# The bucket scatter of a graph network carries finished 128-column rows, and the edge loop gathers nothing

## The chip, the core and the metric

The kernel runs on one core of one Trainium2 chip. The metric is the device time of one execution in microseconds (us). The core has TensorE (PE in the rows; its weight loads are PEld), VectorE (DVE), ScalarE (ACT), GpSimd (POOL) and SyncE (SP), which issues DMAs; "DVEq" or "SPq" in a row is that engine's queue of instructions. SBUF is the memory on the chip, PSUM the accumulators that TensorE writes.

## The reference

Four layers of graph network run over 12,500 nodes with 128 features and 212,500 edges sorted by `dst`. Each is `x = x + layer(relu(layernorm(x)))`. The change is about the second, and about the end of the first, a two-step attention:

```
h = relu(layernorm(x))                       # x: after the first layer's log_softmax was added
e = concat([h[src], h[dst], edge_attr])      # 128 + 128 + 16 columns
m = silu(silu(e @ eW1 + eb1) @ eW2 + eb2)
agg = segment_sum(m, src)                    # by the unsorted end of the edge
x = x + h + silu(concat([h, agg]) @ nW1 + nb1) @ nW2 + nb2
```

## The kernel before

The kernel is one hand-ordered program of blocks; each block gives every engine its own list of instructions, with semaphore waits between them, and ends when all of its engines have ended. The stages in order: index tables; attention step 1 (4 heads) and 2 (1 head), each with one indirect DMA on GpSimd for 128 edges (L827); the edge network; its node update; three more aggregations with one gather for 128 edges (L714).

The edge network has two large stages.

**The bucket scatter** (blocks from L1752). Edges come sorted by `dst`, in 208 batches (`RB`) of 8 tiles (`HALF`) of 128 edges. The sum is by `src`, so every edge goes to the bucket of its `src`: 112 nodes (`BW`) a bucket, each bucket padded to whole tiles of 128 slots, 1776 tiles (`KT`) in all. For one batch VectorE compares the bucket numbers (`pick`, L1832), TensorE adds the one-hots into running counts in PSUM (L1954, L1958, `chains`), and VectorE reads the slot of each edge out of them (`select`, L1842 and L1844, then `number`, L1853). GpSimd then writes 128 records of 18 words (`RW`: 16 attributes, `dst`, place in the bucket) by an indirect DMA for each tile (L1971). Four record buffers are used in turn. Beside this, in steps given by `beside(n)`, the same engines do the log_softmax of the layer before ("soft": L1858, L1792, L1865, L373 for the statistics), the norm of `x` ("turn", ScalarE L403) and the products of `h` with the weights (L1928 to L1946): `tab_b` gets h @ eW1[0:128] + eb1, `tab` gets h @ eW1[128:256], both by node.

**The edge loop** (block from L2025) goes over the 1776 tiles in groups of 4 (`RQ`), 444 groups (`NQ`). SyncE loads the group's records (L2032) and four windows of `tab_b`, one bucket's 112 nodes each (L2035), at addresses it loads from a table. GpSimd gathers the rows of `tab` by `dst` (L2049). VectorE compares the place in the bucket to an iota (L2091), TensorE transposes that one-hot (L2117) and ScalarE copies it out (L2143). TensorE then makes z = gathered rows + window x one-hot (L2108, L2109), ScalarE takes silu (L2147), TensorE multiplies by eW2 (L2123), VectorE adds the bias (L2072), ScalarE takes silu (L2150), TensorE multiplies by the one-hot (L2131), and VectorE adds the four 112-column results into `F` at the bucket's address (L2082). Eight buffers (`LR`) are filled ahead. One step n of an engine's list works on groups n-4, n-2, n, n+2 and n+4, and the z of a group waits for three loads:

```
pe.wait_ge(turned_in.sem, turned_in.after(n + 1))
pe.wait_ge(win_in[s].sem, win_in[s].after((h + 1) * (16 * RQ)))
pe.wait_ge(got[s].sem, got[s].after((h + 1) * (16 * RQ)))
```

An unused slot of a record holds -1 as its place; `rec_d` is filled with such empty records during attention step 1 (L946, 37 DMAs).

## Time and profile before

| | |
|---|---|
| time, three runs | 15800.53, 15833.88, 15834.84 us (median 15833.88) |
| the profiled execution | span 15796.9 us from its first to its last instruction; what its run took outside the span is not listed, and by the three runs it is 4 to 38 us |
| busy share | GpSimd 72%, TensorE 48%, VectorE 42%, ScalarE 10% |
| bucket scatter | first and last scatter start at 4900.5 and 7017.3 us |
| edge loop | first and last gather start at 7031.6 and 9273.2 us |

The busy share is a mean over stages. What a stage is worth is read from the engine that has no gaps in it. "idle ... <-issue" on GpSimd is the pause between two of its DMAs, in which it waited for nothing that the profile shows. A row names line, engine, operation, output<-inputs.

### The profile page before, as it was taken

The numbers are of one execution on the slowest core, as the hardware profiler recorded it, in microseconds if no ns is written. First come the engines' busy times: TensorE is split into PE (matmuls) and PEld (weight loads), VectorE is DVE, ScalarE is ACT, GpSimd is POOL, SyncE is SP. The second block draws the span as 40 slices with busy tenths as digits, with TensorE's granted clock in tenths as the row PEclk, the third lists the DMA queues.
The fourth block names the chain that finished last, engine by engine and source line by source line (L and its number), as shares of the span: only waits on it lengthen the run. The fifth ranks groups of instructions, "written<-read, shape, count | busy, mean of one in ns | idle before, by whom it ended". The sixth has DMA issues, their size and how long they took to land. (4 is left out here: it accounts for less than half of the span.)

```text
span 15796.9 us, 167737 instructions
## 1 busy us (share of the span) xinstructions
PE 7551.0 (48%) x37264; PEld 5970.0 (38%) x37264; DVE 6568.2 (42%) x14422; ACT 1622.5 (10%) x4027; POOL 11420.8 (72%) x12019
## 2 busy tenths in 40 slices
PE   2333333333334344327777765555555555455555
PEld 2322232322222122117777753333343333334444
DVE  5555553555555433435555542222232222422222
ACT  4000000000001100003333320000000000100000
POOL 6777775777775777777777757777767777477776
PEclk5666666666655555559999975555555555555555
DMA  4333322222221111124444452222222222122222
GB/s 135 78 74 74 70 62 64 54 54 54 54 54 37 20 31 31 28 36 107 107 107 107 107 86 54 55 55 69 52 62 54 54 54 55 50 54 54 54 54 64
DMA packets 1273684, 998.10 MB, mean 63 GB/s; under 512 B 709963, under 2 KB 1095368, under 8 KB 1270878
## 3 DMA queue, kind: packets, MB, share of 16 engines
q0 software_dynamic: 384320, 685.84, 18.9%
q1 hardware_dynamic: 657222, 276.88, 6.8%
q10 hardware_dynamic: 231160, 24.66, 1.1%
q8 instruction: 327, 5.36, 0.1%
q14 instruction: 655, 5.37, 0.1%
HBM read 867.49 MB, written 132.36 MB: 63 GB/s over the span
## 5 line engine op out<-in xcount | busy, mean ns | idle before, releaser
L714 POOL DMA_INDIRECT wk<-tab,srcT x4903 | 4626.0, 943 | 1672.9 <-issue 1493.6
L744 PE MATMUL PS<-wk 128*128 128x128 f32 x9870 | 2534.3, 438 | 2840.9 <-DMA wk<-tab,srcT 2840.8
L827 POOL DMA_INDIRECT hs<-tab_g,srcT x3322 | 3145.9, 947 | 1019.5 <-issue 1003.0
L744 PEld LDWEIGHTS PS<-wk 128*128 128x128 f32 x9870 | 2173.6, 324 | 3455.5 <-DMA wk<-tab,srcT 3450.0
L777 DVE TENSOR_TENSOR F<-F,PS 128x512 f32 x1248 | 859.4, 689 | 4514.0 <-PE PS L744 4495.5
L2049 POOL DMA_INDIRECT wk<-tab,hs x1776 | 1677.6, 945 | 578.3 <-issue 539.3
L1971 POOL DMA_INDIRECT rec_d<-hs x1661 | 1608.5, 968 | 540.8 <-issue 505.2
L981 PE MATMUL PS<-wk,hs 128*128 128x128 f32 x6656 | 1272.2, 370 | 681.2 <-DVE hs L1014 652.1
L981 PEld LDWEIGHTS PS<-wk,hs 128*128 128x128 f32 x6656 | 1185.2, 276 | 769.9 <-issue 717.0
L1029 DVE TENSOR_TENSOR F<-F,PS 128x126 f32 x3328 | 950.5, 286 | 662.4 <-ACT hs L916 188.6
L1958 PE MATMUL PS<-hs 128*128 128x448 bf16 x416 | 224.6, 540 | 1281.3 <-DVE hs L1842 1281.3
L729 PE MATMUL PS<-wk 1*128 1x512 bf16 x1248 | 741.3, 594 | 130.2 <-DVE wk L653 130.1
L2108 PE MATMUL PS<-ident,wk 128*128 128x128 f32 x1776 | 503.8, 284 | 569.1 <-DMA wk<-tab,hs 563.2
L653 DVE TENSOR_TENSOR wk<-PS,locT 128x1024 f32<-128x1024 f32 x624 | 759.1, 1217 | 0.1
L965 PE MATMUL PS<-ident,wk 128*128 128x128 f32 (+1 forms) x104 | 45.1, 434 | 1408.7 <-ACT wk L906 1408.7
L2072 DVE TENSOR_TENSOR hs<-PS,wts 128x512 f32<-128x512 f32 x444 | 306.9, 691 | 935.6 <-PE PS L2131 891.8
L2109 PE MATMUL PS<-wk,hs 128*128 128x128 f32 x3552 | 630.4, 280 | 0.0
L1958 PEld LDWEIGHTS PS<-hs 128*128 128x128 bf16 x416 | 43.0, 103 | 1526.5 <-DVE hs L1842 1526.5
L2109 PEld LDWEIGHTS PS<-wk,hs 128*128 128x128 f32 x3552 | 561.1, 199 | 0.0
L965 PEld LDWEIGHTS PS<-ident,wk 128*128 128x128 f32 (+1 forms) x104 | 14.8, 142 | 1435.8 <-ACT wk L906 1435.8
L2082 DVE TENSOR_TENSOR F<-F,PS 128x112 f32 x1776 | 476.5, 268 | 183.4 <-DVE F L2082 8.3
L1014 DVE TENSOR_TENSOR hs<-hs,PS 128x1024 f32<-128x1024 f32 x416 | 496.2, 1213 | 66.7 <-PE PS L970 66.7
(424 smaller groups left out, 9874.7 us busy)
## 6 DMA issues: line engine op xcount, KB each, us to landing
hs<-tab_b SPq DMA_DIRECT2D x1776, 56.0 KB
st<-tab SPq DMA_DIRECT2D x6144, 0.5 KB
wk<-tab,srcT POOLq DMA_INDIRECT x4903
wk<-tab ACTq DMA_DIRECT2D x4096, 0.5 KB
hs<-tab_g,srcT POOLq DMA_INDIRECT x3322
wk<-tab,hs POOLq DMA_INDIRECT x1776
rec_d<-hs POOLq DMA_INDIRECT x1661, 2.1
rec_d<-wk SPq DMA_DIRECT2D x37, 432.0 KB
```

Of the source, the lines that this page charges most:

```text
L653: return v.tensor_tensor(dst, iota_ps[:, 0:w].unsqueeze(1).broadcast_to([P, HALF, w]), loc.unsqueeze(2).broadcast_to([P, HALF, w]), ALU.is ...
L714: pool.indirect_dma_start(gbuf[g % 4 * QUAD + u], None, table, bass.IndirectOffsetOnAxis(srcT[:, edges_of(k)], 0))\
L729: pe.matmul(bank(g % NBK), zeros[:, 0:P], zeros, start=True, stop=False, skip_group_check=True)
L744: last = pe.matmul(to, rows[u], onehot[j], start=False, stop=u == tiles_of(g) - 1, skip_group_check=True)
L777: v.tensor_tensor(cols, cols, bank(g % NBK), ALU.add).then_inc(added.sem, 1)
L827: pool.indirect_dma_start(gt[n % 2][:, j, :], None, table, bass.IndirectOffsetOnAxis(srcT[:, n * BT + j:n * BT + j + 1], 0)).then_inc(half ...
L981: last = pe.matmul(tile_of(in_bank(g), u), gt[s][:, j, 0:D], onehot[j % (2 * HALF)], start=True, stop=True)
L1029: v.tensor_tensor(cols, cols, in_bank(k // QUAD)[:, c + 1:c + P - 1], ALU.add).then_inc(added.sem, 1)
L1971: pool.indirect_dma_start(rec_d, bass.IndirectOffsetOnAxis(slot_i[r][:, j:j + 1], 0), tile_of(rec[r], j, RW), None).then_inc(scattered[r]. ...
L2049: pool.indirect_dma_start(tile_of(b_rows[s], u), None, tab, bass.IndirectOffsetOnAxis(comb[s].bitcast(I32)[:, c:c + 1], 0))\
L2108: pe.matmul(z, tile_of(b_rows[s], u), ident[:, :], is_transpose=True, start=True, stop=False)
L2109: last = pe.matmul(z, tile_of(a_win[s], u), tile_of(combT[d], u), start=False, stop=True)
```

## The change

1. Buckets hold 128 nodes (`BW = P`): 98 buckets, 1764 tiles, 441 groups. The record is now a row of 132 words (`RW`, 528 bytes): 128 finished columns, the place in the bucket as a float, and the same as bf16.
2. The softmax, the norm and the product with eW1[128:256] leave the scatter's block. They run in two passes in a block of their own ahead of it, which stores `tab_b` by node; the rest (h @ eW1[0:128] to `tab`, the node part `part_d`, adding to `x`) stays beside the scatter.
3. In the scatter, a batch now makes its rows: SyncE loads for each tile the window of `tab_b` at the tile's first `dst` (edges are sorted by `dst`) and spreads the batch's 1024 places over all partitions; VectorE turns these into one-hots by node with one 1024-column comparison; TensorE makes window x one-hot + attributes x weights, for 8 tiles; ScalarE copies the result to the record. Three buffers instead of four. GpSimd issues the same 1661 scatters, with 528 bytes a row instead of 72.
4. The edge loop has no gather. It reads the rows in order (L2196 of the changed kernel), the windows from `tab`. The one-hot by edge is one 512-column comparison on VectorE. The transposed one-hot is made without ScalarE: TensorE multiplies a column of places, broadcast, by a bf16 identity (a "product of positions", L2285), and VectorE compares that with the partition's number (L2257).
5. `rec_d` is now filled by 42 DMAs of 2.84 MB (1764 x 128 x 528 bytes = 119 MB) instead of 37 of 0.44 MB. The memset of `F` ahead of the edge sums goes to GpSimd, and the second attention step starts its sums from the layer's bias.

```diff
-BW = 112
+BW = P
 NB = NP // BW
-RW = 18
+RW = D + 4
 RQ = 4
-KT = 1776
+KT = 1764
...
-                            sp.dma_start(fills[1].rearrange("(p m j) w -> p m (j w)", p=P, m=FILLS)[:, n - 1], empty).then_inc(late_zero.sem, 16)
+                            some = slice((n - 1) * FILL_AT_ONCE, n * FILL_AT_ONCE)
+                            sp.dma_start(fills[1].rearrange("(p m j) w -> p m (j w)", p=P, j=FILL)[:, some],
+                                         empty.unsqueeze(1).broadcast_to([P, FILL_AT_ONCE, FILL * RW])).then_inc(late_zero.sem, 16)
...
+                for q in range(NG):
+                    z = z_ps[q % 2]
+                    v.wait_ge(pe_a.sem, pe_a.after(q + 1))
+                    link(v.tensor_reduce(of_group(mx, q), group(z), AX_X, ALU.max))
+                    v.tensor_scalar(of_group(nmx, q), of_group(mx, q), -1.0, None, ALU.mult).then_inc(dve_b.sem, 1)
+                    v.tensor_tensor(in_group(xs, q), in_group(xs, q), z, ALU.add).then_inc(dve_a.sem, 1)
+                    v.wait_ge(dve_a.sem, dve_a.after(q + 1))
...
+                def norm(q):
+                    sg, dg = (group(in_group(a, q)) for a in (xs, hs))
+                    m3, r3 = (of_group(a, q).unsqueeze(2).broadcast_to([P, GRP, D]) for a in (mean, rstd))
+                    link(v.tensor_tensor(dg, sg, m3, ALU.subtract))
+                    v.wait_ge(normed_in.sem, normed_in.after(q))
+                    v.scalar_tensor_tensor(dg, dg, 0.0, r3, ALU.max, ALU.mult).then_inc(normed_in.sem, 1)
+
+                for q in range(NG):
+                    if q + 1 < NG and q + 1 in norm_on_dve:
+                        norm(q + 1)
+                    v.wait_ge(pe_c.sem, pe_c.after(q + 1))
+                    v.wait_ge(half_out[q % 2].sem, half_out[q % 2].after(q // 2 * 16))
...
+                    sp.dma_start(hotT[r], loc_rows_d.rearrange("g (m j) c -> (g m) (j c)", j=HALF)[n:n + 1, :].broadcast_to([P, HALF * P]))\
+                        .then_inc(loc_in[r].sem, 16)
+                    for j in range(HALF):
+                        sp.dma_start(tile_of(b_win[r], j), tab_b[bass.ds(first[j], P), :]).then_inc(wins_in[r].sem, 16)
...
+                    v.tensor_scalar(hotT[r], hotT[r], pcol[:, 0:1], None, ALU.is_equal).then_inc(hot_ready.sem, 1)
...
+                def rows_made(n, h):
+                    r = n % RING3
+                    if h == 0:
+                        pe.wait_ge(hot_ready.sem, hot_ready.after(n + 1))
+                        pe.wait_ge(wins_in[r].sem, wins_in[r].after((n // RING3 + 1) * (16 * HALF)))
+                        pe.wait_ge(attrT_in.sem, attrT_in.after(n + 1))
+                    if n > 0:
+                        pe.wait_ge(u_out.sem, u_out.after(2 * n - 1 + h))
+                    for u in range(QUAD):
+                        j = h * QUAD + u
+                        z = tile_of(u_ps[h], u)
+                        pe.matmul(z, tile_of(hotT[r], j), tile_of(b_win[r], j), start=True, stop=False)
+                        last = pe.matmul(z, attrT[n % 2], in_edge_w(j), start=False, stop=True)
+                    last.then_inc(u_made.sem, 1)
...
+                    for h in range(2):
+                        act.wait_ge(u_made.sem, u_made.after(2 * n + h + 1))
+                        act.copy(in_rec(r)[:, h * QUAD:(h + 1) * QUAD, 0:D], u_ps[h].rearrange("c (j f) -> c j f", f=D))\
+                            .then_inc(u_out.sem, 1)
...
+                for n in range(RB):
+                    if n + 1 < RB:
+                        turn_attr(n + 1)
+                    rows_made(n, 0)
+                    rows_made(n, 1)
+                    slots(n)
...
-                def gather(n, s, i):
-                    pool.wait_ge(rec_in[s].sem, rec_in[s].after((i + 1) * 16))
-
-                    pool.wait_ge(pe_z.sem, pe_z.after(n + 1 - LR))
-                    pool.sem_inc(idx_taken.sem, 1)
-                    for u in range(RQ):
-                        c = u * CW + P
-                        pool.indirect_dma_start(tile_of(b_rows[s], u), None, tab,
-                                                bass.IndirectOffsetOnAxis(comb[s].bitcast(I32)[:, c:c + 1], 0))\
-                            .then_inc(got[s].sem, 16)
...
-                        for u in range(RQ):
-                            c = u * CW
-                            last = v.tensor_scalar(comb[s4][:, c:c + BW], iota_row[:, 0:BW], comb[s4][:, c + P + 1:c + P + 2], None,
-                                                   ALU.is_equal)
-                        last.then_inc(onehot_ready.sem, 1)
+                        v.tensor_tensor(hot[s4].rearrange("p (u c) -> p u c", c=P), every(iota_row[:, :], RQ),
+                                        in_rows(s4)[:, :, D:D + 1].broadcast_to([P, RQ, P]), ALU.is_equal).then_inc(onehot_ready.sem, 1)
+                    if inside(n, MID):
+                        d = s % 2
+                        v.wait_ge(pe_t.sem, pe_t.after(n + MID + 1))
+                        v.wait_ge(pe_z.sem, pe_z.after(n + MID - 1))
+                        v.tensor_scalar(combT[d], bank(2 + d), pcol[:, 0:1], None, ALU.is_equal).then_inc(turned_in.sem, 1)
...
-                            pe.matmul(z, tile_of(b_rows[s], u), ident[:, :], is_transpose=True, start=True, stop=False)
+                            pe.matmul(z, tile_of(u_rows[s], u, RW)[:, 0:D], ident[:, :], is_transpose=True, start=True, stop=False)
...
-                            last = pe.transpose(tile_of(bank(2 + d), u), comb[s2][:, u * CW:u * CW + P], ident[:, :])
+                            c = 2 * (u * RW + D + 1)
+                            last = pe.matmul(tile_of(bank(2 + d), u), u_rows[s2].bitcast(BF16)[:, c:c + 1].broadcast_to([P, P]), ident_h,
+                                             start=True, stop=True)
...
-                    if inside(n, MID):
-                        act.wait_ge(pe_t.sem, pe_t.after(n + MID + 1))
-                        act.wait_ge(pe_z.sem, pe_z.after(n + MID - 1))
-                        act.copy(combT[d], bank(2 + d)).then_inc(turned_in.sem, 1)
```

What TensorE does in the edge loop, a piece of its list before, from one group's transposed one-hots (L2117) to the next group's; `x4` is four in a row.

```order
L2117 MATMUL PS<-ident,hs 128x128 x4
L2123 MATMUL PS<-wts,hs 128x128 x4
L2131 MATMUL PS<-hs 128x112 x4
L2108 MATMUL PS<-ident,wk 128x128
L2109 MATMUL PS<-wk,hs 128x128
L2108 MATMUL PS<-ident,wk 128x128
L2109 MATMUL PS<-wk,hs 128x128
L2108 MATMUL PS<-ident,wk 128x128
L2109 MATMUL PS<-wk,hs 128x128
L2108 MATMUL PS<-ident,wk 128x128
L2109 MATMUL PS<-wk,hs 128x128
```

The same place in the changed kernel: L2276 and L2277 make z, L2285 the product of positions, L2292 is eW2, L2300 the sum by one-hot.

```order
L2285 MATMUL PS<-ident_h,hs 128x128 x4
L2292 MATMUL PS<-wts,wk 128x128 x4
L2300 MATMUL PS<-hs,wk 128x128 x4
L2276 MATMUL PS<-ident,hs 128x128
L2277 MATMUL PS<-wk,hs 128x128
L2276 MATMUL PS<-ident,hs 128x128
L2277 MATMUL PS<-wk,hs 128x128
L2276 MATMUL PS<-ident,hs 128x128
L2277 MATMUL PS<-wk,hs 128x128
L2276 MATMUL PS<-ident,hs 128x128
L2277 MATMUL PS<-wk,hs 128x128
```

The order is the same; the transposes became bf16 products, and the last one has 128 columns.

What VectorE does in one step of the edge loop before: L2072 the bias, L2022 loads four addresses, L2082 the sums into `F`, L2091 the one-hots.

```order
L2072 TENSOR_TENSOR hs<-PS,wts 128x512
L2022 TENSOR_LOAD hs
L2082 ISA
L2082 TENSOR_TENSOR F<-F,PS 128x112
L2082 ISA
L2082 TENSOR_TENSOR F<-F,PS 128x112
L2082 ISA
L2082 TENSOR_TENSOR F<-F,PS 128x112
L2082 ISA
L2082 TENSOR_TENSOR F<-F,PS 128x112
L2091 TENSOR_SCALAR hs<-iota_row,hs 128x112 x4
```

And in the changed kernel, from the same bias (L2232) on.

```order
L2232 TENSOR_TENSOR wk<-PS,wts 128x512
L2181 TENSOR_LOAD wk
L2245 ISA
L2245 TENSOR_TENSOR F<-F,PS 128x128
L2245 ISA
L2245 TENSOR_TENSOR F<-F,PS 128x128
L2245 ISA
L2245 TENSOR_TENSOR F<-F,PS 128x128
L2245 ISA
L2245 TENSOR_TENSOR F<-F,PS 128x128
L2251 TENSOR_TENSOR hs<-iota_row,hs 128x512
L2257 TENSOR_SCALAR wk<-PS,pcol 128x512
```

Four comparisons became one, and the one that replaces ScalarE's copy (L2257) is added at the end of the step.

What TensorE does in the scatter before, three batches in its list: only the counts, with a piece of the work beside (L1928).

```order
L1954 MATMUL PS<-hs 128x448 x2
L1958 MATMUL PS<-hs 128x448 x2
L1954 MATMUL PS<-hs 128x448 x2
L1958 MATMUL PS<-hs 128x448 x2
L1928 MATMUL PS<-ident,F 128x128 x7
L1954 MATMUL PS<-hs 128x448 x2
L1958 MATMUL PS<-hs 128x448 x2
```

In the changed kernel a batch is a transpose of attributes (L2089), eight pairs of L2114 (window x one-hot) and L2115 (attributes x weights), and then the counts; the end of one batch, a piece of work beside (L2122) and the start of the next:

```order
L2114 MATMUL PS<-F 128x128
L2115 MATMUL PS<-wk 128x128
L2096 MATMUL PS<-wk 128x392 x2
L2100 MATMUL PS<-wk 128x392 x2
L2122 MATMUL PS<-ident,hs 128x128 x7
L2089 MATMUL PS<-ident,wk 128x128
L2114 MATMUL PS<-F 128x128
L2115 MATMUL PS<-wk 128x128
```

The seventeen matrix instructions of a batch stand ahead of its counts, on which the slots wait.

## Rows read from the trace of the kernel before

**Rows 1.** The page: busy time, share of the span and instructions of each engine.
```profile
PE 7551.0 (48%) x37264; PEld 5970.0 (38%) x37264; DVE 6568.2 (42%) x14422; ACT 1622.5 (10%) x4027; POOL 11420.8 (72%) x12019
```

**Rows 2.** The line L1971 (scatter): duration min/median/max in ns, first and last start.
```profile
L1971 POOL DMA_INDIRECT rec_d<-hs x1661: 965/969/1103, 4900.5 to 7017.3; - x185
```

**Rows 3.** The line L2049 (gather), and who waited for it (us, times).
```profile
L2049 POOL DMA_INDIRECT wk<-tab,hs x1776: 938/944/1022, 7031.6 to 9273.2; - x198
...
  PE PS L2108: 569.1, 430
```

**Rows 4.** Timeline of a group in the edge loop: start, us, engine, line, [idle before].
```profile
8002.71 0.14 PEld L2108 LDWEIGHTS PS<-ident,wk 128*128 128x128 f32 x1 [1.32 <-issue]
...
8004.43 0.97 PEld L2123 LDWEIGHTS PS<-wts,hs 128*128 128x128 f32 x8
8005.32 0.97 PEld L2131 LDWEIGHTS PS<-hs 128*128 128x128 f32 x8
...
8007.72 0.14 PEld L2108 LDWEIGHTS PS<-ident,wk 128*128 128x128 f32 x1 [1.42 <-issue]
```

**Rows 5.** Timeline of VectorE in the same group.
```profile
8006.58 0.69 DVE L2072 TENSOR_TENSOR hs<-PS,wts 128x512 f32<-128x512 f32 x1 [1.90 <-PE PS L2131]
8007.19 1.47 DVE L2082 TENSOR_TENSOR F<-F,PS 128x112 f32 x4
8008.85 0.90 DVE L2091 TENSOR_SCALAR hs<-iota_row,hs 128x112 f32<-128x112 f32 x4 [0.19 <-issue]
```

**Rows 6.** Timeline: the z of the first group and of the last but one.
```profile
7038.29 0.18 PEld L2108 LDWEIGHTS PS<-ident,wk 128*128 128x128 f32 x1 [3.04 <-issue]
...
9272.61 0.14 PEld L2108 LDWEIGHTS PS<-ident,wk 128*128 128x128 f32 x1 [4.02 <-issue]
```

**Rows 7.** Timeline of SyncE's queue where the loop starts and all buffers are free.
```profile
7034.43 0.39 SPq L2032 DMA_DIRECT2D hs<-rec_d  x1
...
7037.23 0.39 SPq L2032 DMA_DIRECT2D hs<-rec_d  x1
```

**Rows 8.** Timeline of the counts of one batch in the scatter.
```profile
6005.90 0.61 DVE L1842 TENSOR_TENSOR hs<-PS,hs 128x448 f32<-128x448 f32 x1
...
6007.76 0.55 PE L1958 MATMUL PS<-hs 128*128 128x448 bf16 x1 [0.82 <-DVE hs L1842]
```

**Rows 9.** Timeline of TensorE at the lower clock, beside the scatter and in an aggregation.
```profile
6021.61 0.80 PE L1943 MATMUL PS<-F,ident 128*128 128x128 f32 x2
...
6023.06 0.80 PE L1943 MATMUL PS<-F,ident 128*128 128x128 f32 x2
...
12006.24 1.78 PEld L744 LDWEIGHTS PS<-wk 128*128 128x128 f32 x8 [2.78 <-DMA wk<-tab,srcT]
```

**Rows 10.** Stretches: us; busy us of PE, PEld, DVE, ACT, POOL; granted clock; DMA share; GB/s.
```profile
380.00:390.00 10.00, 0.00 (x0) 0.00 (x0) 9.72 (x10) 0.31 (x1) 7.56 (x9) 0.50 1.07 319
...
6000.00:6002.00 2.00, 2.00 (x19) 2.00 (x18) 0.00 (x0) 0.00 (x0) 1.57 (x2) 0.94 0.07 9
...
7500.00:9200.00 1700.00, 1276.49 (x10834) 1227.33 (x10833) 862.36 (x3052) 614.31 (x1017) 1285.20 (x1361) 0.99 0.46 107
```

**Rows 11.** Groups by form, 4905 to 5480 us: what the new block takes over.
```profile
L1792 ACT ACTIVATE wk<-PS,sm 128x128 f32<-128x128 f32 x98 | 34.5, 374 | 22.7 <-DVE sm L1859 22.6
...
L373 DVE BATCH_NORM_STATS2 st<-xs 128x6 f32<-128x128 f32 x98 | 20.3, 278 | 0.5
...
L1858 DVE TENSOR_REDUCE sm<-PS 128x7 f32<-128x896 f32 x14 | 15.2, 1083 | 0.0
```

**Rows 12.** The line L403 (norm on ScalarE).
```profile
L403 ACT ACTIVATE F<-xs,nmr,rstd x98: 477/478/492, 5486.2 to 6547.5; 128x128 f32<-128x128 f32 x98
```

**Rows 13.** Timeline in the index stage: GpSimd's indirect DMAs beside long VectorE instructions.
```profile
205.13 1.88 DVE L1513 TENSOR_TENSOR hs<-hs 128x1663 f32<-128x1663 f32 x1
...
205.92 1.94 POOL L1357 DMA_INDIRECT ex<-ald,start_i  x1 [0.30 <-issue]
```

**Rows 14.** The line L827 (gathers of both attention steps, 528 and 516 bytes a row).
```profile
L827 POOL DMA_INDIRECT hs<-tab_g,srcT x3322: 940/944/2490, 321.8 to 4763.4; - x196
```

More of the change, by code:

```diff
@@ L1752, in build @@
+        z_ps = [PS[:, 1024 + b * 1024:1024 + b * 1024 + GW] for b in range(2)]
+        norm_on_dve = [q for q in range(NG) if q % 2]
+        rec = [F[:, r * HALF * RW:(r + 1) * HALF * RW] for r in range(RING3)]
         with nc.Block() as block:
@@ new lines, in _ @@
+                for q in range(NG):
+                    if q + 1 < NG and q + 1 in norm_on_dve:
+                        norm(q + 1)
+                    v.wait_ge(pe_c.sem, pe_c.after(q + 1))
+                    v.wait_ge(half_out[q % 2].sem, half_out[q % 2].after(q // 2 * 16))
+                    v.tensor_tensor(group(out_b[q % 2]), group(z_ps[1]), every(eb1), ALU.add).then_inc(dve_c.sem, 1)
+        for s in (pe_a, pe_b, pe_c, act_a, act_b, dve_a, dve_b, dve_c, normed_in):
+            s.passed(NG)
@@ L1877, in side @@
-                    if what == "norm" and ph == 2:
-                        v.wait_ge(msg_ready.sem, msg_ready.after(1))
-                        link(v.reciprocal(rstd[:, :], rstd[:, :]))
-                        v.scalar_tensor_tensor(nmr[:, :], sum_m, -0.5, rstd[:, :], ALU.mult, ALU.mult).then_inc(h1_ready.sem, 1)
-                    if what == "turn" and ph == 4:
-                        if q == 0:
-                            v.wait_ge(loads.sem, loads.after(16 * 9))
-                        v.wait_ge(pe_c.sem, pe_c.after(q + 1))
-                        for b in range(2):
-                            v.wait_ge(half_out[b].sem, half_out[b].after(16 * q))
-                        v.tensor_tensor(group(out_b), group(made_b), every(eb1), ALU.add)
-                        v.tensor_copy(out_a, logits).then_inc(dve_c.sem, 1)
@@ L1999, in build @@
[L1999 to L2004 removed]
+        u_rows = [in_hs(RQ * RW) for _ in range(LR)]
+        a_win = [in_hs(RQ * P) for _ in range(LR)]
@@ L2005, in build @@
+        hot = [in_hs(RQ * P) for _ in range(LR)]
+        combT, h1, msg = ([wk[:, (2 * n + d) * RQ * P:(2 * n + d + 1) * RQ * P] for d in range(2)] for n in range(3))
+        bases = wk[0:1, 6 * RQ * P:6 * RQ * P + KT].bitcast(I32)
+        in_rows = lambda s: u_rows[s].rearrange("e (u w) -> e u w", w=RW)
         starts = ebi[0:1, :].rearrange("a (g u) -> a g u", u=QUAD)
+        at_base = lambda n, eng: nc.values_load_multi_w_load_instructions(
+            bases[0:1, bass.ds(n * RQ, RQ)], engines=[eng], min_val=0, max_val=NP - P,
+            skip_runtime_bounds_check_because="the table holds first nodes of buckets")[1]
@@ L2053, in _ @@
-                for n in range(NQ):
-                    gather(n, n % LR, n // LR)
+                pool.memset(F[:, :], 0.0).then_inc(edge_clear.sem, 1)
             def steps(eng, step):
```

585 lines of the change are left out of this document (340 added, 245 removed).

## The prediction

> **What bounds the kernel now.** I read first the busy shares of the page [rows 1]: GpSimd is busy 72% of the span, and nearly all of that is indirect DMAs. Then the two lines of it that the change touches. The scatter L1971 runs from 4900.5 to 7017.3 us, so 2116.8 us for 1660 steps, 1.275 us each, of which 0.97 is the instruction and 0.30 the pause after it [rows 2]. No slot is later than that, so this stage is 1661 x 1.275 = 2118 us whatever the other engines do below that pace. The gather L2049 runs from 7031.6 to 9273.2 us, 1.263 us each, and it is what TensorE's z waits for: 569.1 us in 430 waits, nearly one in every group [rows 3].
>
> Then the timeline of one group [rows 4]. z starts at 8002.71 and the next at 8007.72: a period of 5.01 us, which is four gathers. Over the whole loop it is (9272.61 - 7038.29) / 444 = 5.03 us, since the late row is where the last but one group starts and a few steps are longer [rows 6]. Inside, TensorE needs 1.72 us for z and the transposes (8002.71 to 8004.43), 0.89 for eW2 (to 8005.32) and again 0.89 for the sum, since it is eight instructions of the same pace: 3.5 us. It then idles 1.4 us. VectorE begins a step when TensorE's sum has ended [rows 5]. So the loop is bound by GpSimd's gathers, and TensorE is next.
>
> **The change part by part.**
>
> *Edge loop, the gather leaves.* What is late next? TensorE: the order shows the same 4 + 4 + 4 + 4 + 4 products. The eight rows for eW2 take 0.89 us and the eight of the sum as long, and I take 128 instead of 112 columns as free, as the weight load sets that pace. The bf16 products replace four transposes of about 0.44 us; I take the same. Floor: 3.5 us. VectorE: the bias takes 0.61 until its successor starts, the four sums 1.47 [rows 5]; from 0.27 us at 112 columns and 0.69 at 512 a column costs about 1 ns, so 128 columns add 0.07. The two new instructions have 512 columns, like the bias: 0.61 each. Sum 0.61 + 1.54 + 0.61 + 0.61 = 3.4 us. Its step still starts only after TensorE's sum (the bias of group n-2 waits for the sum of group n-4), but what it makes (the transposed one-hot of n+2) is wanted two steps later, so the two overlap and do not add. SyncE: with all buffers free it issued a group every 7037.23 - 7034.43 = 2.80 us, address loads included [rows 7], and the new list is as long. DMA: 1024 rows of 512 or 528 bytes, 0.53 MB in a group; the stretch from 7500 moved 107 GB/s at a share of 0.46 [rows 10], the new rate is 0.53 MB / 3.7 us = 144 GB/s, share about 0.6. ScalarE loses a copy and is not near. So the period is TensorE's 3.5 plus a little for waits of both on each other: bounds 3.5 and 4.2, I take 3.7. Loop: 441 x 3.7 = 1632 us against 444 x 5.03 = 2234 us: **-602 us**. The granted clock was 0.99 with TensorE idle a quarter of the time [rows 10]; it will be busier.
>
> *The new block ahead of the scatter.* This work was hidden under the scatter and is now bare, with GpSimd idle. First pass, 14 groups: VectorE does a maximum (1.08), one addition of 896 columns (the same 1.08) and seven statistics (20.3 / 98 = 0.21 each, 1.5), with two small waits 3.9 us; ScalarE seven exponentials, 34.5 / 14 = 2.5 us and the reads of their sums, alongside [rows 11]. 14 x 3.9 = 55 us. Second pass: the norm of even groups is seven instructions of 0.48 on ScalarE [rows 12], 3.3 us, that of odd ones two of about 1.1 on VectorE, in a fixed order, with two copies of about 0.9 and TensorE's transposes and products between: about 7.5 us for two groups, 53 us. Loads, square root, stores and the block's ends: 20 us. **+128 us**, between 100 (everything overlapped) and 180 (each wait in series).
>
> *Scatter, GpSimd.* The same 1661 instructions. A row is 528 bytes instead of 72; the gathers of the attention steps with the same size take 0.944 us [rows 14] and the 512-byte ones 0.944 [rows 3], so size is not what they cost. Pace unchanged, 0, if a batch of eight (10.2 us) stays the slowest.
>
> *Scatter, TensorE.* A batch now has 1 + 8 x 2 fp32 products, 33 instructions as the trace counts them. At the higher clock (2.4 GHz) they go at 0.89 / 8 = 0.111 us [rows 4], at the lower (1.2 GHz) at 1.78 / 8 = 0.222 [rows 9]: 3.7 or 7.3 us. The counts come after: from the first multiplication at 6005.90 to the end of the last count at 6008.31 is 2.4 us, and 0.55 for the first count [rows 8], 3.0 us. So 6.7 or 10.3 us, against 10.2. At the lower clock it would be level, and the work beside (two dozen products for 8 batches, in 112 of them) would add some 0.8 us in a batch. But a dense burst gets the higher clock: in the 2 us from 6000 TensorE was busy throughout and was granted 0.94 [rows 10]. So I take a cost of 0, upper bound 208 x 0.1 + 112 x 0.8 = 110 us.
>
> *Scatter, VectorE.* A batch adds one comparison of 1024 columns (about 1.1 us) to some 4 us of work in 10.2; no cost of its own. But it may hold GpSimd up. At 205.13 VectorE ran an instruction of 1.88 us with two SBUF inputs, and the indirect DMA beside it took 1.94 us, not 0.97 [rows 13]: half of the VectorE time was lost to GpSimd. The new 1024-column comparison has one SBUF input and a per-partition number, the form of L2091, beside which 1776 gathers stayed at a maximum of 1.022 us [rows 3]. So I take 0 for it, at most 208 x 1.1 / 2 = 115. The work beside has two SBUF inputs now (log_softmax into `x`, and the bias): 14 x (7 x 0.2 + 1.1) / 2 = **+17 us**.
>
> The Trainium skill, "SBUF — State Buffer" (section "SBUF: two separate sides"), says that a VectorE instruction with two SBUF inputs or in a two-port mode locks GpSimd out of a shared port, and that descriptors of GpSimd's DMAs cannot be written meanwhile; the stretched DMA agrees. By that rule the comparison would cost something only if it ran in such a mode; the sum would then be 115 us higher, and by the row of L2091 it is not.
>
> *Scatter, DMA.* Per batch 0.5 MB of windows, 0.5 MB of spread places, 0.54 MB of records, 1.6 MB in 10.2 us, 157 GB/s. Above what the loop moved, far below the 319 of the stretch from 380 us [rows 10]. Three buffers of records last 20 us of GpSimd's work. Cost 0.
>
> *The fill.* 119 MB in 42 pieces, one for each 40 us of attention step 1. The fill of 6.3 MB that was running from 380 to 390 us filled the DMA engines (share 1.07, 319 GB/s), and GpSimd stayed at 7.56 us busy in 10, its own pace [rows 10]. A piece of 2.84 MB takes about 11 of 40 us, early in a block whose last gather is 40 us later. Cost 0, at most 40.
>
> *Small parts*: seven VectorE instructions and a short block go, the scatter's pipeline starts a few us later. Taken as 0, within 10.
>
> **Sum** against the profiled span of 15796.9: -602 + 128 + 17 = -457. From the median of the runs, 15833.9, which lies 37 above that span: **15377 us**.
>
> **Rivals.**
>
> 1. *The loop's next bound is not TensorE's floor.* VectorE's 3.4 us has 14 semaphore waits between short instructions, and both engines hand over to each other within one step; or the 144 GB/s makes rows late. Period 4.2 to 4.7: loop 1852 to 2073, time 15,600 to 15,820. For it: VectorE at 3.4 is within 0.1 of TensorE. Against: the buffers lie 8 groups ahead.
>
> 2. *TensorE bounds the scatter at the lower clock*, or VectorE locks GpSimd out for half of its comparison: +110 or +115. Time about 15,490.
>
> 3. *Slower than before.* The fp32 products of two kinds alternate, and where two kinds did so beside the scatter, four instructions took 6023.06 - 6021.61 = 1.45 us, 0.36 each [rows 9]. One of them had a single row of weights, which ours have not, and in the loop two kinds alternate without loss. If it held, 33 x 0.36 + 3.0 = 14.9 us for a batch instead of 10.2: 208 x 4.7 = +980, time 16,350. It decides from 10.2 + 457 / 208 = 12.4 us a batch on.
>
> 4. *The block ahead costs more*, since it has long chains between three engines. With both passes wholly in series (VectorE 3.9 + ScalarE 2.5 + TensorE about 3 in the first, and as much in the second) it is 14 x 2 x 9 = 250 us, time 15,500.
>
> **Chances.** The forecast with its own range, 15,290 to 15,470: 0.58. Rival 1: 0.13. Rival 2: 0.12. Rival 4: 0.07. Rival 3: 0.06. Two of the milder ones together, or something unseen within the gain: 0.04. The range for 8 in 10 starts at a loop of 3.5 us and a block of 100 us (-690 + 100 + 17 gives 15,260) and takes in rivals 2 and 4 and the milder part of rival 1: 15,260 to 15,600. A difference under 0.3% (47 us) is about what this measurement can't tell from none. Faster by more than that: 0.92; within: 0.02 (rival 1 at its far end with another); slower: 0.06.
>
> **What would show it.** Loop: the starts of z 3.5 to 3.9 us apart, little idle on TensorE, VectorE about 90% busy. Between the end of attention and the first scatter about 130 us more. Scatters still 1.275 us apart with a maximum near 1.1, except beside the work with two SBUF inputs. TensorE's granted clock in the scatter well above the lower level (0.5). Attention step 1 of the same length. The forecast is wrong if the starts of z are over 4.2 us apart, if the scatter stage is over 2240 us long, or if the new block takes over 200 us.

## The result, and the profile after

The changed kernel took **15393.43 us** (median of four runs, 15388.24 to 15397.06) against 15833.72 before on the same chip: ratio 0.9724, 95% interval 0.9711 to 0.9738. Forecast were 15377 us, within 15260 to 15600. The page now begins so (it answers to [rows 1]):

```profile
span 15386.5 us, 184524 instructions
...
PE 8032.7 (52%) x43529; PEld 6673.4 (43%) x43529; DVE 6849.4 (45%) x13750; ACT 1544.7 (10%) x4111; POOL 9832.8 (64%) x10246
```

The scatter of the changed kernel, with GpSimd's idle time and what ended it (us, times), beside [rows 2]:

```profile
L2153 POOL DMA_INDIRECT rec_d<-F,wk x1661: 968/972/1866, 5075.8 to 7238.1; - x185
its engine sat idle before it (us, times) until:
  issue: 501.5, 1643
  ACT F L1992: 103.4, 1
  ACT F L1995: 4.0, 13
```

After its first wait (103 us, for the new block) GpSimd waits for other engines a few microseconds in all, so it still sets this stage; but the longest scatter takes 1.866 us where it took 1.103.

TensorE at the edge loop's z, beside [rows 3, 6]. Min/median/max in ns, first and last start in us, then idle time:

```profile
L2276 PEld LDWEIGHTS PS<-ident,hs x1764: 137/143/230, 7264.6 to 8862.3; 128*128 128x128 f32 x196
...
  DVE wk L2257: 165.9, 438
```

The wait of 569.1 us for gathers has gone. What z waits for now is VectorE's comparison behind the product of positions. The 165.9 us count each of 219 waits twice: 103.8 us before the weight loads and 62.1 us before the multiplications, and it is the latter that stand beside 569.1. Two groups on TensorE, the rows at which a group's z, product of positions, eW2 and sum start, beside [rows 4]:

```profile
8000.77 0.14 PEld L2276 LDWEIGHTS PS<-ident,hs 128*128 128x128 f32 x1 [0.73 <-DVE wk L2257]
...
8002.05 0.32 PEld L2285 LDWEIGHTS PS<-ident_h,hs 128*128 128x128 bf16 x4
8002.33 0.97 PEld L2292 LDWEIGHTS PS<-wts,wk 128*128 128x128 f32 x8
8003.22 0.97 PEld L2300 LDWEIGHTS PS<-hs,wk 128*128 128x128 f32 x8
8004.11 0.14 PEld L2276 LDWEIGHTS PS<-ident,hs 128*128 128x128 f32 x1
...
8007.95 0.14 PEld L2276 LDWEIGHTS PS<-ident,hs 128*128 128x128 f32 x1 [0.37 <-DVE wk L2257]
```

And VectorE in the same time, beside [rows 5]:

```profile
8000.64 0.68 DVE L2232 TENSOR_TENSOR wk<-PS,wts 128x512 f32<-128x512 f32 x1
8001.23 1.53 DVE L2245 TENSOR_TENSOR F<-F,PS 128x128 f32 x4
8002.69 0.68 DVE L2251 TENSOR_TENSOR hs<-iota_row,hs 128x512 f32<-128x512 f32 x1
8003.29 0.75 DVE L2257 TENSOR_SCALAR wk<-PS,pcol 128x512 f32<-128x512 f32 x1
8004.49 0.69 DVE L2232 TENSOR_TENSOR wk<-PS,wts 128x512 f32<-128x512 f32 x1 [0.46 <-PE PS L2300]
...
8007.16 0.75 DVE L2257 TENSOR_SCALAR wk<-PS,pcol 128x512 f32<-128x512 f32 x1
8007.89 0.69 DVE L2232 TENSOR_TENSOR wk<-PS,wts 128x512 f32<-128x512 f32 x1
```

Steps of two kinds alternate: 3.34 us (8000.77 to 8004.11, TensorE without a gap) and 3.84 us (to 8007.95, z late by 0.37 for L2257). One step in eight is longer, as the one that ends with the first row above: it began at 7996.61, so it took 4.16 us, and z came 0.73 us late. VectorE's bias had started late in it, 0.75 us idle instead of 0.46:

```profile
7996.61 0.14 PEld L2276 LDWEIGHTS PS<-ident,hs 128*128 128x128 f32 x1
...
7997.31 0.69 DVE L2232 TENSOR_TENSOR wk<-PS,wts 128x512 f32<-128x512 f32 x1 [0.75 <-PE PS L2300]
```

There are 54 such steps in the loop; in each, VectorE pauses 0.40 us between the end of its wait and the bias. Why it does is not shown.

Stretches, beside [rows 10] (us; busy us of PE, PEld, DVE, ACT, POOL; granted clock; DMA share; GB/s); the first is in the scatter, the second in the loop:

```profile
5500.00:6250.00 750.00, 478.22 (x2878) 411.39 (x2877) 319.05 (x601) 120.08 (x378) 574.49 (x576) 0.83 0.62 171
7300.00:8800.00 1500.00, 1445.27 (x13206) 1401.38 (x13203) 1236.68 (x2890) 507.38 (x826) 0.00 (x0) 1.00 0.57 149
```

The gathers of the next stage, first before the change, then after:

```profile
L714 POOL DMA_INDIRECT wk<-tab,srcT x4903: 938/944/962, 9396.1 to 15755.5; - x197
...
L720 POOL DMA_INDIRECT wk<-tab,srcT x4903: 943/947/991, 8972.0 to 15345.5; - x197
```

Where the time went, by the same landmarks in both traces: up to the last attention gather +17.0 us (4763.4 to 4780.4); from there to the first scatter 137.1 to 295.4, +158.3; scatters 2116.8 to 2162.3, +45.5; last scatter to the first z +5.5; first z to the first gather of the next stage 2357.8 to 1707.4, -650.4; the rest +13.6. Together -410.4, the difference of the two spans.

The last +13.6 are mostly of one execution: its 4903 gathers had a median of 947 ns. The same kernel run again (below) had 944, the median of before, and 6361.2 us for that stage against 6359.4.

### The profile page after: what moved, and what is told of

Its sections match the earlier page's. It is cut to its first block and busy times, and to the rows that moved or that the text cites. A ratio compares the mean times of both kernels' runs of the same rounds, so it can differ in the third digit from the quotient of the medians.

```text
span 15386.5 us, 184524 instructions
## 1 busy us (share of the span) xinstructions
PE 8032.7 (52%) x43529; PEld 6673.4 (43%) x43529; DVE 6849.4 (45%) x13750; ACT 1544.7 (10%) x4111; POOL 9832.8 (64%) x10246
## 5 line engine op out<-in xcount | busy, mean ns | idle before, releaser
L750 PE MATMUL PS<-wk 128*128 128x128 f32 x9870 | 2527.3, 436 | 2864.0 <-DMA wk<-tab,srcT 2863.9
L750 PEld LDWEIGHTS PS<-wk 128*128 128x128 f32 x9870 | 2167.1, 323 | 3476.2 <-DMA wk<-tab,srcT 3471.8
L2153 POOL DMA_INDIRECT rec_d<-F,wk x1661 | 1656.6, 997 | 610.1 <-issue 501.5
L2114 PE MATMUL PS<-F 128*128 128x128 f32 x3328 | 838.0, 343 | 537.3 <-ACT F L1995 429.0
L2114 PEld LDWEIGHTS PS<-F 128*128 128x128 f32 x3328 | 676.3, 252 | 578.0 <-DVE F L2020 423.9
L2115 PE MATMUL PS<-wk 128*128 128x128 f32 x3328 | 801.8, 331 | 0.0
L2115 PEld LDWEIGHTS PS<-wk 128*128 128x128 f32 x3328 | 667.7, 249 | 0.0
L2277 PE MATMUL PS<-wk,hs 128*128 128x128 f32 x3528 | 612.0, 275 | 0.0
L2037 DVE TENSOR_TENSOR wk<-PS,wk 128x392 f32<-128x392 f32 x416 | 233.5, 561 | 841.3 <-PE PS L2096 841.2
L2245 DVE TENSOR_TENSOR F<-F,PS 128x128 f32 x1764 | 503.6, 285 | 174.1 <-DVE F L2245 0.6
L2277 PEld LDWEIGHTS PS<-wk,hs 128*128 128x128 f32 x3528 | 546.7, 195 | 0.0
```

Source lines behind the costliest of these rows:

```text
L750: last = pe.matmul(to, rows[u], onehot[j], start=False, stop=u == tiles_of(g) - 1, skip_group_check=True)
L2114: pe.matmul(z, tile_of(hotT[r], j), tile_of(b_win[r], j), start=True, stop=False)
L2115: last = pe.matmul(z, attrT[n % 2], in_edge_w(j), start=False, stop=True)
L2153: pool.indirect_dma_start(rec_d, bass.IndirectOffsetOnAxis(slot_i[r][:, j:j + 1], 0), tile_of(rec[r], j, RW), None).then_inc(scattered[r]. ...
L2277: last = pe.matmul(z, tile_of(a_win[s], u), tile_of(combT[d], u), start=False, stop=True)
```

## The experiments

A profiled span and a median of four runs stand for each. The kernel before took 15800 to 15806 us in all three sets of runs, so they can be set beside each other. In the set of the result above it took 15833.72, and the changed kernel 15393.43 where the yardstick took 15365.96: both about 30 us more, at the same ratio.

**The changed kernel again**, as the yardstick.

> The changed kernel as it stands, beside the three that follow, as their yardstick. Its first profiled execution had GpSimd's gathers at a median of 947 ns where all the others have 944; theory: that is a matter of the single execution and accounts for the 14 us by which its last stage (4903 gathers) was longer than before. Then this one, at 944, has 6360 us from the first to the last of those gathers and a span near 15360; otherwise 6373 us again. The rest as measured: scatter 2159-2163 us, loop 1580-1598 us.

15365.96 us, span 15369.5, ratio 0.9722 (0.9706 to 0.9738).

```profile
L720 POOL DMA_INDIRECT wk<-tab,srcT x4903: 938/944/987, 8966.9 to 15328.1; - x197
```

6361.2 us: as expected, an execution's own pace. The span was expected near 15360. Its scatter took 2160.6 us and its loop 1597.2.

**The gather alone, taken out of the kernel before.** In place of the indirect gathers (L2049) one SyncE DMA a group:

```diff
-                    for u in range(RQ):
-                        c = u * CW + P
-                        pool.indirect_dma_start(tile_of(b_rows[s], u), None, tab, ...)
+                    m = n % 24 * (RQ * P)
+                    sp.dma_start(b_rows[s]..., tab[m:m + RQ * P, :]...).then_inc(got[s].sem, 16)
```

> The kernel before, with its 1776 indirect gathers of the edge loop replaced by one plain DMA of 512 fixed rows for each group, issued by SyncE; it leaves out which rows are added, and nothing else is changed. Theory: the gathers on GpSimd alone set 5.03 us a group, so the old loop without them falls to TensorE's 3.5 to 3.8 us a group, the loop from 2241 to 1560-1690 us, the time to 15150-15290; the rest of the change gives nothing in the loop. Rival: part of the gain came from the change's other edits in the loop (one comparison for four, no copy on ScalarE, fewer columns' worth of instructions, GpSimd's port): then the period here stays at 4.0 to 4.6 and the time at 15360 to 15620.

15149.46 us, ratio 0.9585 (0.9569 to 0.9601). TensorE's z, with no wait behind it:

```profile
L2095 PEld LDWEIGHTS PS<-ident,wk x1776: 140/143/230, 7040.4 to 8632.0; 128*128 128x128 f32 x198
```

1591.6 us over 444 groups, 3.58 each. The old loop without its gathers is as fast as the new one (1597.7 over 441). So taking the gathers out gives the whole gain of the loop. The other edits in it add nothing on balance; the runs below show that they make TensorE's work shorter and VectorE's longer.

**The product of positions undone** (TensorE transposes the one-hot, ScalarE copies it, L2257 is gone):

```diff
-                        v.tensor_scalar(combT[d], bank(2 + d), pcol[:, 0:1], None, ALU.is_equal).then_inc(turned_in.sem, 1)
...
-                            last = pe.matmul(tile_of(bank(2 + d), u), u_rows[s2].bitcast(BF16)[:, c:c + 1].broadcast_to([P, P]), ident_h, ...)
+                            last = pe.transpose(tile_of(bank(2 + d), u), tile_of(hot[s2], u), ident[:, :])
...
+                        act.copy(combT[d], bank(2 + d)).then_inc(turned_in.sem, 1)
```

> The changed kernel, with the product of positions in the edge loop undone: TensorE transposes the one-hot (four float32 transposes instead of four bf16 products) and ScalarE copies the result out, so VectorE's L2257 is gone. Theory: the loop's step alternates between a TensorE-bound one (3.34 us) and a VectorE-bound one (3.84 us), so 0.74 us less on VectorE gives 3.35-3.5 us a group, 55 to 120 us off the time: 15275-15340. Rival: the one-hot's chain is now longer (comparison, transpose, copy, z) or the bf16 products were cheaper on TensorE than transposes; then the period stays at 3.6 or rises to 3.8-4.0, time 15390 to 15560.

15335.37 us, ratio 0.9700 (0.9684 to 0.9716). One group of it on TensorE:

```profile
8003.06 0.47 PEld L2279 LDWEIGHTS PS<-ident,hs 128*128 128x128 f32 x4
8003.50 0.97 PEld L2285 LDWEIGHTS PS<-wts,wk 128*128 128x128 f32 x8
...
8006.62 0.47 PEld L2279 LDWEIGHTS PS<-ident,hs 128*128 128x128 f32 x4
```

Period 3.56 us with TensorE busy in all of the stretch from 7300 to 8500, loop 1561.5 us. VectorE's load was indeed what made the slow steps, but the transposes take 0.44 us where the bf16 products took 0.28 (8002.05 to 8002.33 above), so the gain over the yardstick is 36 us in the loop, 31 in the time, below the 55 expected. About half of that is uncertain: beside the two runs below whose loop has none of the 54 pauses of 0.40 us (1579.3 and 1581.9 us), it is 18 to 20 us.

**The edge one-hots on GpSimd**, the product of positions kept:

```diff
-                        v.tensor_tensor(hot[s4]..., every(iota_row[:, :], RQ), in_rows(s4)[:, :, D:D + 1]..., ALU.is_equal)
+                        for u in range(RQ):
+                            last = pool.tensor_scalar(tile_of(hot[s4], u), iota_row[:, :], in_rows(s4)[:, u, D:D + 1], None, ALU.is_equal)
```

> The changed kernel, with the edge loop's one-hots by place (L2251, 0.68 us of VectorE in a group) made on GpSimd, which is idle there, as four comparisons of 128 columns. The product of positions stays. Theory: every second step is VectorE-bound at 3.84 us and the others TensorE-bound at 3.34 us; with 0.68 us off VectorE all steps go at TensorE's 3.34 us: 441 x (3.58 - 3.34) = 105 us less than the changed kernel on the same chip. Rival A: two engines that hand over twice within one step cost 0.2 us whatever the load: period stays at 3.5-3.6, gain under 35 us. Rival B: GpSimd needs over 0.8 us for 128 columns and becomes the bound: loop longer than before this edit.

15261.52 us, ratio 0.9656 (0.9640 to 0.9672): 104 less than the yardstick, 105 expected; 98.7 of it lie in the loop. z and the work that went to GpSimd:

```profile
L2278 PEld LDWEIGHTS PS<-ident,hs x1764: 137/143/231, 7249.3 to 8747.8; 128*128 128x128 f32 x196
...
L2229 POOL TENSOR_SCALAR hs<-iota_row,hs x1764: 590/601/1657, 7248.1 to 8739.0; 128x128 f32<-128x128 f32 x196
```

1498.5 / 441 = 3.40 us. GpSimd takes 0.60 for 128 columns, 2.4 in a group, which is hidden. This settles the loop: after the gathers, VectorE is next in every second step, TensorE's 3.4 us the floor.

**The scatter's comparison with a PSUM input** (L2020; `bank 7` holds a copy of the partition's number):

```diff
-                    v.tensor_scalar(hotT[r], hotT[r], pcol[:, 0:1], None, ALU.is_equal).then_inc(hot_ready.sem, 1)
+                    v.tensor_tensor(hotT[r], hotT[r], PS[:, 7 * 512 + NB:7 * 512 + NB + 1].broadcast_to([P, HALF * P]), ALU.is_equal)\
+                        .then_inc(hot_ready.sem, 1)
```

> The changed kernel, with one edit: the scatter's 1024-column comparison (L2020) reads the partition's number from a PSUM column instead of taking it as a per-partition number, so it becomes an instruction with one SBUF and one PSUM input. Theory: in its present form the comparison (0.75 us) holds up GpSimd's indirect DMA once in a batch. Then this comparison gets slower (1.0 to 1.2 us), the scatter's mean falls from 0.997 to 0.970 us and the stage from 2162 to 2115-2125 us: 40 us off the time, 15345-15365. Rival A: the 528-byte rows, or the DMA traffic beside them, stretch some scatters: mean stays at 0.99-1.00, stage stays at 2155-2165, time 15385-15400. Rival B: any VectorE work of this size does it: the stage gets longer than 2162.

15310.99 us, ratio 0.9688 (0.9672 to 0.9705).

```profile
L2155 POOL DMA_INDIRECT rec_d<-F,wk x1661: 965/969/1733, 5069.4 to 7190.6; - x185
...
L2021 DVE TENSOR_TENSOR F<-F,PS x208: 1205/1214/1222, 5057.8 to 7143.3; 128x1024 f32<-128x1024 f32 x104
```

The comparison went from 0.75 to 1.21 us, and the stage from 2160.6 to 2121.2. A longer VectorE instruction that GpSimd does not feel: the form of the instruction costs, not its length, nor the 528-byte rows, nor the traffic. (The time fell by 55, below the range, since the loop took 1579.3 us here, with the same code. It took 1581.9 with the norms on ScalarE below, and 1597 in the four other runs whose loop was not edited. The traces show where the 15 to 18 us lie: each of those four has 54 steps with the pause of 0.40 us before VectorE's bias, which makes a step of 3.84 us one of 4.15, and 54 x 0.31 = 17 us; these two have none there. What brings the pause or takes it away is open.)

**The comparison in two instructions**, subtract and compare with 0, first right behind each other, then with the second between the two selects:

```diff
+                    link(v.tensor_scalar(hotT[r], hotT[r], pcol[:, 0:1], None, ALU.subtract))
+                    v.tensor_scalar(hotT[r], hotT[r], 0.0, None, ALU.is_equal).then_inc(hot_ready.sem, 1)
```

> The changed kernel, with the scatter's 1024-column comparison split in two instructions of the same size and of one SBUF input each: the partition's number is subtracted, then the difference compared with 0. Theory (each such instruction, at 0.75 us, holds up GpSimd's indirect DMA): the loss doubles, from 0.028 to 0.055 us a scatter on average, the stage from 2162 to 2195-2210 us, time 35 to 50 us above the changed kernel's on the same chip. Rival (what stretches is the DMA traffic, or the first run's gain came from somewhere else): stage within 5 us of 2162, time the same within 10.

> The changed kernel, with the scatter's comparison again in two instructions of 1024 columns (0.75 and 0.69 us), but the second one no longer right behind the first: it stands between the two selects, some 5 us later. Theory (GpSimd's indirect DMA needs something that VectorE holds at two points of its 1.27 us, and a second instruction right behind the first runs in the gap between these points): spaced apart, the second one collides as freely as the first, and costs 0.69 x 0.69 / (2 x 1.275) = 0.19 us a batch more, 39 us over 208 batches: scatter stage 2192-2202 us against 2161 with one and 2172 with both together. Rival (a batch loses about 0.2 us once, whatever is added, or the second form holds nothing up): stage stays at 2160-2175.

15373.01 and 15394.43 us, ratios 0.9727 (0.9710 to 0.9743) and 0.9742 (0.9726 to 0.9759). The scatters of the first, then of the second:

```profile
L2154 POOL DMA_INDIRECT rec_d<-F,wk x1661: 965/970/1770, 5068.1 to 7239.8; - x185
```

```profile
L2160 POOL DMA_INDIRECT rec_d<-F,wk x1661: 965/969/1752, 5069.4 to 7260.4; - x185
```

2171.7 and 2191.0 us, against 2160.6 with one. The doubling in place missed its forecast (2195 to 2210): +11 us only. Spaced apart, the same two instructions cost +30, 1 us below the range of 2192 to 2202 and far from the rival's 2160 to 2175. So the cost does add, but depends on where in GpSimd's 1.27 us the instruction falls; the last section shows how.

**All norms ahead of the scatter on ScalarE**:

```diff
-        norm_on_dve = [q for q in range(NG) if q % 2]
+        norm_on_dve = []
```

> The changed kernel, with the norm of all 14 groups of the second pass ahead of the scatter on ScalarE (seven instructions a group), none on VectorE. Theory: the second pass of now 74 us (10.55 us per two groups) is a chain in which the VectorE norm and the ScalarE norm of neighbouring groups follow one another rather than overlap; with ScalarE alone it runs at ScalarE's pace, 14 x (3.3 + 0.5) = 53 us, 20 us off: 15370-15380. Rival: the two do overlap and the pass is held by the copies, transposes and products behind them; then ScalarE alone is slower, 14 x 5.3 = 74 us or up to 95 us, time unchanged or up to 20 us more.

15331.2 us, ratio 0.9700 (0.9684 to 0.9716). ScalarE in the second pass:

```profile
4982.28 2.81 ACT L409 ACTIVATE hs<-xs,nmr,rstd 128x128 f32<-128x128 f32 x7
4985.23 0.91 ACT L1839 COPY wk<-PS 128x896 f32<-128x896 f32 x1
4986.03 2.81 ACT L409 ACTIVATE hs<-xs,nmr,rstd 128x128 f32<-128x128 f32 x7
```

3.5 us a group, and 274.9 us from the last attention gather to the first scatter instead of 294.8 in the yardstick. The two engines had been taking turns, not sharing. The time fell by 35 us, more than the 20 expected: the other 15 are the loop without its pauses, above.

**Three and four of these edits together.**

> The changed kernel with three edits together: the scatter's comparison with a PSUM input, all norms ahead of the scatter on ScalarE, the edge loop's one-hots by place on GpSimd. If the three places are independent stages, the gains add: 41 + 20 + 105 = 166 us less than the changed kernel on the same chip, near 15190 if that one has 15355; if the third gives nothing, 61 us less, near 15295.

> The kernel of the three edits, with a fourth: the copy that starts the sums of the second attention step from the layer's bias (13056 columns) reads the bias from a PSUM column. Theory: this copy (6.96 us) held up one gather of GpSimd, which took 7.56 us; with a PSUM input the copy gets slower (about 13.7 us), but holds nothing up: no gather of that step over 2.5 us, 6.6 us less than with three edits. Rival: the slower copy delays VectorE's first work in that step and the gathers wait for it: the same time as with three edits or up to 7 us more.

15203.11 us, ratio 0.9621 (0.9605 to 0.9637): 163 less than the yardstick, 166 expected from the sum. With the fourth 15192.82, ratio 0.9614 (0.9598 to 0.9630), the fastest kernel of this study: 10 less, where 6.6 was expected, but on another chip. From the first to the last attention gather it is 3.3 us (4448.9 to 4445.6), and the longest gather there is now 2.54 us. The gather that a copy of 13056 columns had held up, in the changed kernel and then with four edits, where the copy (L1009) takes twice as long:

```profile
2734.67 7.57 POOL L833 DMA_INDIRECT hs<-tab_g,srcT  x1 [3.87 <-POOLq L836]
```

```profile
2731.80 0.94 POOL L833 DMA_INDIRECT hs<-tab_g,srcT  x1 [3.80 <-POOLq L836]
...
2731.78 13.76 DVE L1009 COPY F<-PS 128x13056 f32<-128x13056 f32 x1
```

## Why the prediction came out near, step by step

*The loop's next bound: right, the size near.* Forecast: gathers bound it, then TensorE at 3.5 with VectorE at 3.4, period 3.7, -602. Measured: period 3.62, from the first to the last z 1597.7 instead of 2248.2 us, -650. Two errors pointed one way. The bf16 products, for which I took the transposes' 0.44, take 0.28, so TensorE's floor is not 3.5 but 3.4, as the run with the one-hots on GpSimd shows. And the old loop was counted as 444 x 5.03 = 2234, 14 us short: the row at 9272.61, taken for the last but one group, has two more behind it. L2257 takes 0.75 where I took 0.61. That VectorE makes z late was expected as "waits of both on each other"; that it does so in every second step only was not, and neither was the pause in one step of eight. Clock 1.00, DMA share 0.57 (forecast 0.6), VectorE 82% busy (forecast 90%).

*The block ahead: too cheap.* Forecast +128 (55 + 53 + 20), measured +158, within the bounds of 100 and 180. The first pass ran at the forecast pace: starts of L1847 at 4939.09, 4943.03 and 4946.72. The step that failed is the second pass, 7.5 us for two groups; it took 10.5. VectorE there:

```profile
4988.43 1.09 DVE L1880 TENSOR_TENSOR wk<-PS,wts 128x896 f32<-128x896 f32 x1 [6.62 <-PE PS L1808]
...
4998.89 1.09 DVE L1880 TENSOR_TENSOR wk<-PS,wts 128x896 f32<-128x896 f32 x1 [4.17 <-PE PS L1808]
```

and ScalarE's next norm waits for the norm of VectorE:

```profile
4994.76 2.80 ACT L409 ACTIVATE hs<-xs,nmr,rstd 128x128 f32<-128x128 f32 x7 [4.44 <-DVE hs L1873]
```

I had added two engines' work as if side by side. Seven pairs times 3 us are 21 us, and moving all norms to one engine took 20 away. With its start and end the second pass took 77.6 us instead of 53, and what is outside both passes 27 instead of 20.

*VectorE's comparison beside the scatter: wrong.* Forecast 0, "the form of L2091". Measured +44 for the stage, 39 of it by this instruction. The error was to judge by the kind of instruction. L2091 has a scalar operand too, but 112 columns, and at 0.27 us a piece its duration does not tell at which rate it runs. The row held a sign all the same: its gathers went up to 1.022 us, those of L714 above only to 0.962. In the trace of before, 39 of the 1776 took over 0.965 us, all beside L2091, and lost 1.5 us together. By the reading of the last section an instruction of 0.27 us can cost a DMA 0.14 us at most. L2020 takes 0.75 us for 1024 columns, where L1849's addition of 896 needs 1.08: its rate gives it away. At 1.21 us, with a PSUM input, it costs nothing. My price for this case (half of its time) was 115, since I priced 1.1 us of it; at 0.75 us that rule would have given 78.

The Trainium skill, "VectorE: DVE Perf Modes" (section "Mode 2×_2P — use both read ports for one tensor"), says that a float32 `tensor_scalar` from SBUF to SBUF gets twice the rate by using both read ports, and that PSUM or a second tensor rules this out. The 0.75 and 1.21 us agree. With the rule on the shared port that the prediction quoted, it names this cost in advance; I had the rule and put the instruction on its wrong side. I had also left out a condition of that rule of the Trainium skill ("SBUF — State Buffer", section "SBUF: two separate sides"): with two SBUF inputs VectorE takes the port only against a GpSimd instruction that reads SBUF, and the descriptors are held up by the two-port mode. Here additions with two SBUF inputs did stretch the indirect DMAs, by up to 0.76 us, as the next paragraph shows.

*Side work with two SBUF inputs: right in kind, too dear.* Forecast +17. With the comparison out of the way (PSUM input) all 1661 scatters together took 1616.0 us, against 1661 x 0.969 = 1609.5: 6.5 us. They sit in 18 scatters of over 1.02 us between 5113 and 6200 us, the longest 1.733, and those over 1.12 us lie beside the bias addition of 896 columns, one a group. One of 1.12 us lies beside the seven 128-column instructions of the softmax, which otherwise cost 0.1 us or less.

*TensorE in the scatter, 0: right.* Rival 3's 0.36 us for an instruction of two alternating kinds was not seen. Weight loads of one batch (x2 is one product), and the two stretches that they lie in (columns as above), at the lower clock, 1.2 GHz, and at the higher, 2.4 GHz:

```profile
6101.82 0.50 PEld L2114 LDWEIGHTS PS<-F 128*128 128x128 f32 x2 [3.35 <-DVE F L2020]
6102.20 0.55 PEld L2115 LDWEIGHTS PS<-wk 128*128 128x128 f32 x2
...
6105.03 0.30 PEld L2114 LDWEIGHTS PS<-F 128*128 128x128 f32 x2
6105.26 0.30 PEld L2115 LDWEIGHTS PS<-wk 128*128 128x128 f32 x2
```

```profile
6101.80:6104.70 2.90, 2.85 (x13) 2.88 (x14) 0.78 (x1) 0.56 (x2) 2.29 (x3) 0.50 0.44 87
6105.10:6106.80 1.70, 1.70 (x17) 1.70 (x17) 0.00 (x0) 0.00 (x0) 1.10 (x2) 1.00 0.12 40
```

From 6102.20 on, 0.21 us an instruction (0.43 for two) and then 0.11, as forecast; the granted clock was 0.83 over the stage.

*Row size, DMA, fill: 0, right.* The median scatter is 0.969 us in the yardstick, as before. Attention step 1, with its fill of 119 MB, ran from 323.2 to 2405.6 us there, 2082.4 against 2081.6 (321.8 to 2403.3). That step 2 starts its sums from the bias was in the list of the change, but not in the sum. It cost 6.6 us, in one gather.

*The rivals.* None came true as a whole. The loop stayed below 4.2 us, the block below 200 us. Rival 2 held in its half on VectorE, at 39 us instead of 115. Rival 1 named the hand-over between VectorE and TensorE, and it is there, but it keeps the mean at 3.62 us and not at 4.2 or more.

Against its own span the forecast of -457 missed by 47: -48 for the loop, +30 for the block, +28 for the scatter (+45 measured, 17 forecast), +17 up to the end of the attention, +19 for the rest, of which 14 were that execution's slower gathers. The median missed by 16 only, since it lay 7 us above the span and not 37 as before.

Part of the 47 compares unlike executions: the profiled one before had gathers of 944 ns, the one after of 947. Against the yardstick's trace (944 ns, span 15369.5) the forecast missed by 30: -49 for the loop, +30 for the block, +27 for the scatter, +15 up to the end of the attention, +7 for the rest. By medians the change gave -440, and -437 in the yardstick's set, so it missed by 17 and 20. The 37 us by which the sum was shifted are such a difference between executions, and hardly time outside the span, which was 1.7 us in the profiled run of the changed kernel. The three slower executions before were not profiled, so its cause is not shown; 3 ns on each of 11,662 indirect DMAs would be 35 us, which is an estimate from the medians of 944 and 947.

So the total was near for the loop's sake; the terms for the second pass and the comparison were wrong, and their errors were covered by the loop's, which went the other way. That they cancelled is luck.

## What to carry to other kernels

When a bound is removed, write down the second and third engine of the loop by their instructions' measured times: here VectorE (3.8 us in every second step) and TensorE (3.4) were close, and 0.7 us off VectorE was worth 104 us more. Beside GpSimd's indirect DMAs, look at VectorE instructions by their rate (columns per us) and their inputs, not by name: a long one that is fast, or that has two SBUF inputs, holds GpSimd up, and reading one operand from PSUM made the comparison slower and free. Two engines that take turns in a pass can be slower than one alone, as they were here; whether a buffer between them would have helped was not tried.

## What the runs showed that I had not expected

GpSimd's indirect DMA and a fast VectorE instruction hold each other up at two points of the DMA only. This is read from when they start and end; no trace shows what they share. In the changed kernel run again, a scatter and the comparison beside it:

```profile
6273.41 1.26 POOL L2153 DMA_INDIRECT rec_d<-F,wk  x1 [0.31 <-issue]
...
6273.09 0.75 DVE L2020 TENSOR_SCALAR F<-F,pcol 128x1024 f32<-128x1024 f32 x1
...
6283.90 0.98 POOL L2153 DMA_INDIRECT rec_d<-F,wk  x1 [0.30 <-issue]
...
6284.01 0.74 DVE L2020 TENSOR_SCALAR F<-F,pcol 128x1024 f32<-128x1024 f32 x1
```

The first comparison ends at 6273.84, 0.43 us after the scatter's start, and the scatter is 0.29 us longer than 0.97. The second starts 0.11 after the start, ends at 0.85, and costs 0.01. From the 150 comparisons between 5600 and 7160 us: in all 88 cases in which one began 0.6 to 0.09 us before a scatter, that scatter was longer by the comparison's end minus 0.135 us, within 0.025. Those that began 0.15 to 0.45 after its start made it longer by their end minus about 0.85. Those that began 0.5 to 0.7 after it cost that DMA nothing and the next one about 0.05 us, but took up to 0.97 us themselves: VectorE waited. Eleven began 0.08 to 0.01 before a scatter and cost it nothing, though they ended 0.73 after its start: here the DMA seems to have come first. So a DMA that comes second goes on as if it needed what they share at 0.13 us, and it needs it again from about 0.5 us on, which it can put off to 0.85 without loss. The same holds for the long copy: it ran 2735.97 to 2742.93 in the yardstick, the gather beside it started at 2736.18, and 6.75 - 0.13 + 0.94 = 7.56 us, its duration.

That fits the miss of the doubled comparison. The first point is passed at the end of the first instruction; the second one can wait for another 0.7 us, and the second instruction is 0.69 us long. In the run with two, comparisons from 5679.88 to 5680.63 and from 5680.66 to 5681.36 stood beside a scatter that began at 5680.09 and took 1.38 us; by the first alone it would be 0.97 + 0.54 - 0.13 = 1.38. In the Trainium skill, "SBUF — State Buffer" (section "SBUF: two separate sides"), the shared pair is held for a whole instruction of either engine. For VectorE's instruction the rows agree; GpSimd's DMA, by the second pair of rows above, lets a whole 0.74 us instruction pass inside its own 0.98.

A VectorE memset of the same 13056 columns (10.94 us at 2730.37 in the kernel before) left the gathers beside it at 0.94 us.
